# Final layer norm inside the last block's loop, its expert weights split earlier, the routing's tokens split at once, part of the gate's one-hots on ACT

### What is the reference?

```python
# second block: top 2 of 8 experts for every token, hidden size 512
topk_scores, topk_idx = jax.lax.top_k(gate_scores, K)
...
# fourth block: h = _layernorm(x); two of 8 experts for every sample, hidden size 256
logits = jnp.mean(h, axis=1) @ Wr + br            # from these: top_i, top_w for each sample
hid = gelu(h @ W1[e] + b1[e]); y = hid @ W2[e] + b2[e]
out = w[0] * y[0] + w[1] * y[1]
x = x + _layer_norm(out + h, gamma, beta)
```

### What was edited?

The fourth block's 8 weight matrices are read and split once, during the expert stage, and stored; `last_block` reads both parts by GpSimd's queue. `routing` turns both parts of the LSTM's result on PE by matmuls with a rounded identity, sums the columns on PE, and writes the normed tokens straight from the bank as a high part (ACT) and a low part (DVE). `last_block` joins both later stages: one bank for each expert's result, the expert weights applied to the results, then rows minus their mean by matmuls with a centring matrix (identity minus 1/128), moments on DVE, the power -1/2 on POOL, gamma and residual on DVE, one sample behind. In the gate stage, ACT writes 22 of 32 groups of four B tiles, as relu(1 - |lane - place|); the tokens' factors move to the A tiles, and the ring grows from 8 to 16.

```diff
+            act.wait_ge(idn, 2)
+            act.activation(res.identR[:, :], ident[:, :], ACT.Copy).then_inc(idn, 1)
...
-        W = 8
+        W = 16
+        Q = 4
...
+        def by_act(m):
+            return m % 3 != 2
...
+            act.wait_ge(step, PLACED)
+            for m in range(2 * G // Q):
+                if not by_act(m):
+                    continue
+                n = m - m // 3
+                for c in range(m * Q, (m + 1) * Q):
+                    ins = act.activation(away[:, n % 2, c % Q, :], lane[:], ACT.Abs,
+                                         bias=neg[:, c // G, c % G:c % G + 1])
+                ins.then_inc(far, 1)
+                act.wait_ge(far, n + 1)
+                if m >= W // Q:
+                    act.wait_ge(inverted, m * Q - W + Q)
+                s = m * Q % W
+                act.activation(B1[:, s:s + Q, :], away[:, n % 2], ACT.Relu, bias=ones[:, 0:1],
+                               scale=-1.0).then_inc(hot_act, 1)
...
-                dve.tensor_scalar(B1[:, c % W, :], lane[:], lan[:, x, g:g + 1], float(2.0 ** g),
-                                  ALU.is_equal, ALU.mult).then_inc(hot, 1)
-                dve.tensor_scalar(A1[:, c % W, :], block_row[:], blk[:, x, g:g + 1], token[:, 0:1],
+                if not by_act(c // Q):
+                    dve.tensor_scalar(B1[:, c % W, :], lane[:], lan[:, x, g:g + 1], None,
+                                      ALU.is_equal).then_inc(hot_b, 1)
+                dve.tensor_scalar(A1[:, c % W, :], block_row[:], blk[:, x, g:g + 1], token[:, g:g + 1],
...
+                if j % 4 == 0 and 0 <= j // 4 - 2 < E:
+                    r = j // 4 - 2
+                    sp.wait_ge(rlo, r + 1)
+                    sp.dma_start(hsplit[r], parts[:, r % 2].rearrange("p y n -> p (y n)").bitcast(F32))\
+                        .then_inc(rout[r % 2], 16)
+                if j % 4 == 0 and 0 <= j // 4 - 1 < E:
+                    r = j // 4 - 1
+                    sp.dma_start(raw[:, r % 2, :], d["hw"][r]).then_inc(rin[r % 2], 16)
...
+            def last_high(r):
+                act.wait_ge(rin[r % 2], 16 * (r // 2 + 1))
+                if r >= 2:
+                    act.wait_ge(rout[r % 2], 16 * (r // 2))
+                act.activation(parts[:, r % 2, 0, :], raw[:, r % 2, :], ACT.Copy).then_inc(rhi, 1)
...
-            def evac(t):
+            def x_high(t):
                 act.wait_ge(back, t + 1)
-                act.activation(XN[:, cols(t)], ps[2 + t % 2][:, :], ACT.Copy,
-                               accum_out=xsum[:, t:t + 1]).then_inc(kept, 1)
-
-            unrolled(B, [(scale, 2), (deviations, 1), (evac, 3)])
+                act.activation(res.HH[:, cols(t)], ps[1 + t % 3][:, :], ACT.Copy).then_inc(xh, 1)
+
+            unrolled(B, [(deviations, 0), (x_high, 2), (scale, 0)])
...
-            unrolled(B, [(add, 1), (moments, 1), (total, 0), (scales, 1)])
+            def x_low(t):
+                dve.wait_ge(xh, t + 1)
+                dve.tensor_tensor(res.HL[:, cols(t)], ps[1 + t % 3][:, :], res.HH[:, cols(t)].bitcast(F32),
+                                  ALU.subtract).then_inc(xl, 1)
+
+            unrolled(B, [(norm, 0), (x_low, 3), (scales, 0)])
...
+                    pe.matmul(o, res.HL[:, c], res.identR[:, :], start=True, stop=False)
+                    ins = pe.matmul(o, res.HH[:, c], res.identR[:, :], start=False, stop=True)
                 ins.then_inc(turned, 1)
 
             def turn_back(t):
                 pe.wait_ge(normed, t + 1)
-                if t >= 2:
-                    pe.wait_ge(kept, t - 1)
-                for k in range(K):
-                    ins = pe.transpose(ps[2 + t % 2][:, k * P:(k + 1) * P], xt[:, t % R, k, :], res.ident[:, :])
+                if t >= 3:
+                    pe.wait_ge(xl, t - 2)
+                for k in range(K):
+                    ins = pe.transpose(ps[1 + t % 3][:, k * P:(k + 1) * P], xt[:, t % R, k, :], res.ident[:, :])
                 ins.then_inc(back, 1)
-
-            unrolled(B, [(turn, 0), (turn_back, 2)])
+                for k in range(K):
+                    ins = pe.matmul(ps[4][:, t:t + 1], xt[:, t % R, k, :], column[:, :], start=k == 0,
+                                    stop=k == K - 1)
+                ins.then_inc(sumd, 1)
+
+            pe.wait_ge(cst, 1)
+            unrolled(B, [(turn, 0), (turn_back, 1)])
...
-def chosen_experts(nc, ps, res, XN, d, rt):
+def last_block(nc, ps, res, d, rt, hsplit, out):
...
+            def weights(t):
+                for x in range(2):
+                    e = pool.value_load(rt.index[0:1, x * B + t:x * B + t + 1], min_val=0, max_val=E - 1)
+                    if t >= WR:
+                        pool.wait_ge(m2, (t - WR + 1) * F)
+                    pool.dma_start(w[:, t % WR, x].rearrange("p y n -> p (y n)"),
+                                   hsplit[bass.ds(e, 1), :, :].rearrange("o p n -> (o p) n"))\
+                        .then_inc(win[t % WR], 16)
...
+                pool.wait_ge(vard, t + 1)
+                pool.tensor_tensor(inv[:, groups(t)], var[:, groups(t)], minus_half[:, :], ALU.pow)\
+                    .then_inc(rsd, 1)
...
+            def hidden(c):
+                t, q = c // F, c % F
+                b = rt.bias1[:, q, t:t + 1]
+                act.wait_ge(m1, c + 1)
+                if c >= 2:
+                    act.wait_ge(lod, c - 1)
+                act.activation(hf[:, c % 2, :], ps[q][:, :], ACT.Gelu, bias=b).then_inc(hfd, 1)
+                if not high_by_dve(c):
+                    if c >= F:
+                        act.wait_ge(m2, c - F + 1)
+                    act.activation(hH[:, q, :], ps[q][:, :], ACT.Gelu, bias=b).then_inc(hha, 1)
...
+                act.activation(tb[:, t % 2, :], y_bank(t, 1)[:, :], ACT.Identity, bias=rt.bias2[:, t:t + 1],
+                               scale=rt.weight[:, 1, t:t + 1]).then_inc(tbd, 1)
...
+            def low(c):
+                q = c % F
+                dve.wait_ge(hfd, c + 1)
+                if c >= F:
+                    dve.wait_ge(m2, c - F + 1)
+                if high_by_dve(c):
+                    dve.tensor_copy(hH[:, q, :], hf[:, c % 2, :]).then_inc(hhd, 1)
+                    dve.wait_ge(hhd, c // F + 1)
+                else:
+                    dve.wait_ge(hha, act_highs(c) + 1)
+                dve.tensor_tensor(hL[:, q, :], hf[:, c % 2, :], hH[:, q, :].bitcast(F32),
+                                  ALU.subtract).then_inc(lod, 1)
...
+                dve.scalar_tensor_tensor(z[:, t % 2, :], y_bank(t, 0)[:, :], rt.weight[:, 0, t:t + 1],
+                                         tb[:, t % 2, :], ALU.mult, ALU.add).then_inc(zd, 1)
...
+                    ins = dve.bn_stats(stats[:, t * K + k, :], ps[7][:, k * P:(k + 1) * P])
                 ins.then_inc(statd, 1)
                 dve.wait_ge(statd, t + 1)
                 for c in range(t * K, (t + 1) * K):
                     ins = dve.bn_aggr(mean[:, c, :], stats[:, c, :])
                 ins.then_inc(mvd, 1)
-
-            def scales(t):
-                dve.wait_ge(sdd, t + 1)
-                dve.reciprocal(inv[:, groups(t)], dev[:, groups(t)]).then_inc(rsd, 1)
+                dve.wait_ge(mvd, t + 1)
+                dve.tensor_scalar(var[:, groups(t)], mean[:, groups(t), 1], EPS, None, ALU.add).then_inc(vard, 1)
...
+            def by_gamma(t):
                 dve.wait_ge(rsd, t + 1)
-                dve.scalar_tensor_tensor(nmr[:, groups(t)], mean[:, groups(t), 0], -1.0, inv[:, groups(t)],
-                                         ALU.mult, ALU.mult).then_inc(nmd, 1)
-
-            def by_gamma(t):
-                dve.wait_ge(normed, t + 1)
-                if t >= 2:
-                    dve.wait_ge(addd, t - 1)
-                dve.tensor_tensor(zg[:, t % 2], z[:, t % 2], gamma[:].unsqueeze(1).to_broadcast([P, K, P]),
-                                  ALU.mult).then_inc(scaled, 1)
-
-            unrolled(B, [(moments, 0), (by_gamma, 2), (scales, 0)])
+                for k in range(K):
+                    c = t * K + k
+                    ins = dve.scalar_tensor_tensor(zg[:, t % 2, k, :], ps[7][:, k * P:(k + 1) * P],
+                                                   inv[:, c:c + 1], gamma[:, :], ALU.mult, ALU.mult)
+                ins.then_inc(scaled, 1)
+
+            def residual(t):
+                dve.wait_ge(scaled, t + 1)
+                if t >= OR:
+                    dve.wait_ge(stored[t % OR], 16 * (t // OR))
+                dve.tensor_tensor(o[:, t % OR], zg[:, t % 2], res.XT[:, groups(t), :], ALU.add).then_inc(addd, 1)
...
+            for t in range(B):
+                c = t * F
+                if t:
+                    combine(t - 1)
+                low(c + 2)
+                low(c + 3)
+                if t:
+                    moments(t - 1)
+                if t + 1 < B:
+                    low(c + 4)
+                if t:
+                    by_gamma(t - 1)
```

(182 more changed lines are left out.)

162 lines of the change are left out of this document (55 added, 107 removed).

### What does the profiler show before the change?

How to read it: one execution, slowest core, us unless ns; L and a number is a source line. 1 busy time by engine, 2 the same in 40 slices (tenths; PEclk the granted TensorE clock), 3 DMA queues, 4 the chain that set the end, 5 groups by cost and what they waited for, 6 DMA issues and landing times. The chain is left out here.

```text
span 1370.0 us, 17683 instructions
## 1 busy us (share of the span) xinstructions
PE 1011.3 (74%) x4475; PEld 785.5 (57%) x4475; DVE 981.9 (72%) x2645; ACT 822.6 (60%) x1537; POOL 536.8 (39%) x529
## 2 busy tenths in 40 slices
PE   1784758575989999670687888988899935388851
PEld 1563447423878888550576776677887824255631
DVE  7565868895656666352677766877887877499978
ACT  3684857301878888461344447877787746277754
POOL 1354710004757777507777700111222113244424
PEclk9998965555999999885788999999999955599975
DMA  4596012103879888944232200000000000122102
GB/s 194 173 318 245 0 31 63 31 1 96 248 194 248 252 238 256 167 98 117 81 110 81 52 7 1 1 0 1 1 1 1 0 3 1 37 79 77 54 34 92
DMA packets 70099, 126.18 MB, mean 92 GB/s; under 512 B 14512, under 2 KB 51904, under 8 KB 62208
## 3 DMA queue, kind: packets, MB, share of 16 engines
q0 software_dynamic: 17008, 66.08, 17.8%
q1 hardware_dynamic: 53008, 59.14, 13.2%
HBM read 89.80 MB, written 35.39 MB: 91 GB/s over the span
## 5 line engine op out<-in xcount | busy, mean ns | idle before, releaser
L863 POOL DMA_INDIRECT e_xt<-token_rows,slot_token x156 | 159.7, 1024 | 188.9 <-POOLq L90 141.7
L939 DVE TENSOR_TENSOR e_hL<-e_hf,e_hH 128x512 fp32r<-128x512 f32 x156 | 107.9, 692 | 107.5 <-ACT e_hH L897 105.9
L1414 ACT ACTIVATE g_gates<-bank,lb 128x512 f32<-128x512 f32 (+1 forms) x252 | 141.5, 645 | 60.6 <-PE bank L260 56.4
L1390 POOL CAST g_xsL<-HL 128x512 fp32r<-128x512 f32 (+1 forms) x56 | 49.0, 878 | 242.2 <-PE bank L260 175.7
L1089 POOL DMA_INDIRECT f_y<-slot_rows,pos x128 | 124.1, 969 | 39.0 <-issue 39.0
L893 ACT ACTIVATE e_hf<-bank,e_bias 128x512 f32<-128x512 f32 x156 | 107.7, 690 | 20.5 <-PE bank L260 8.0
L258 PE MATMUL bank<-g_xsH,lwL 128*128 128x512 f32 (+1 forms) x204 | 75.4, 370 | 19.4 <-ACT g_xsH L1423 16.4
L1762 POOL TENSOR_TENSOR i_wL<-i_raw,i_wH 128x512 fp32r<-128x512 f32 x32 | 52.7, 1647 | 78.0 <-DVE i_wH L1803 44.3
L897 ACT ACTIVATE e_hH<-bank,e_bias 128x512 fp32r<-128x512 f32 x117 | 80.0, 684 | 0.0
L258 PE MATMUL bank<-e_hH,e_w 128*128 128x512 f32 x156 | 62.9, 403 | 16.7 <-DVE e_hL L939 16.5
L259 PE MATMUL bank<-g_xsL,lwH 128*128 128x512 f32 (+1 forms) x204 | 73.7, 361 | 0.0
(11 more groups left out here) (355 smaller groups left out, 3310.1 us busy)
## 6 DMA issues: line engine op xcount, KB each, us to landing
e_w<-split_parts POOLq DMA_DIRECT2D x39, 1024.0 KB, 5.9
split_parts<-b_parts SPq DMA_DIRECT2D x16, 1024.0 KB, 5.0
slot_rows<-e_yt SPq DMA_DIRECT2D x39, 256.0 KB, 4.4
b_raw<-in_tosplit SPq DMA_DIRECT2D x16, 512.0 KB, 5.9
i_raw<-in_hw SPq DMA_DIRECT2D x64, 128.0 KB, 2.1
XT<-in_x_tm SPq DMA_DIRECT2D x4, 1024.0 KB, 7.9
token_rows<-d_xt SPq DMA_DIRECT2D x16, 256.0 KB, 2.3
out_x<-j_o SPq DMA_DIRECT2D x16, 256.0 KB, 2.0
```

The lines of the kernel that those rows point to most:

```text
L863: pool.indirect_dma_start(out=xt[:, j % XR, k, :], out_offset=None, in_=xs, in_offset=bass.IndirectOffsetOnAxis(ap=res.slot_token[:, c:c + ...
L939: dve.tensor_tensor(hL[:, c % R, :], hf[:, c % 2, :], hH[:, c % R, :].bitcast(F32), ALU.subtract).then_inc(lod, 1)
L1390: pool.tensor_copy(w.shaped(xsL[:, v % XR, 0:w.n]), w.tokens(res.HL, g, c, s).bitcast(F32))\
L1414: ins = act.activation(gates[:, k % GR, gate, 0:w.n], ps[4 * u + gate][:, 0:w.n], ACT.Tanh if gate == 2 else ACT.Sigmoid, bias=res.lb[:, o ...
```

### How long did it take before?

| | before |
|---|---|
| median of 3 | 1372.48 us |
| profiled execution, its own time | 1371.64 us |
| its span in the profile | 1370.0 us |
| mean granted TensorE clock | 0.839 |
| PE busy | 1011.3 us (74%) |
| DVE busy | 981.9 us (72%) |
| ACT busy | 822.6 us (60%) |
| POOL busy | 536.8 us (39%) |

### What did the forecast say?

The prediction took the fourth block as serial stages, its last loop bound by DVE, and the gate stage as limited by ACT. Its sum was 1372.5 - 42 - 8 - 1 + 2, about 1323 us, range 1303 to 1341.

### Faster or slower?

Faster: a run takes 1.4% less time than it did.

| | before | after |
|---|---|---|
| median | 1372.12 us (1369.01 to 1375.47, 4 runs) | 1352.55 us (1346.08 to 1354.67, 4 runs) |
| ratio, 95% interval | | 0.9863 (0.9832 to 0.9894) |
| profiled execution, its time and span | 1371.64, 1370.0 us | 1354.67, 1353.1 us |
| PE, DVE, ACT, POOL busy | 1011, 982, 823, 537 us | 1045, 936, 835, 498 us |

A forecast was written before the change was run, and what follows sets the result against it.

The forecast's parts named there:

- The final norm leaves as a stage: Fourth block: removing the final norm's serial stage saves 58 us, with 5 paid in the loop and 12 behind the last matmul.
- The last loop is bound by DVE, with 6.9 us of work and 0.5 of waits a sample: Loop of the last experts: DVE's period goes from 7.07 to 7.4 us per sample, 5 us more over 16 samples.
- Weights that arrive split save 1.5 us ahead of the last block's first matmul: Start of the last block: weights already split, with Gelu's table loaded, save 1.5 us ahead of the first matmul.
- Routing gains 8 us from turns that run ahead, at more PE work: Routing: removing DVE's 0.92 us wait for the turn cuts the period from 3.85 to 3.3 us, -8 over 16 samples.
- The one-hots gain 1 us: Gate stage: ACT becomes the limit at 2.25 us per group, 22 groups in 50 us, as long as DVE; -1.
- The expert stage loses 2 us to transfers: Expert stage: 6 MB more transfers beside a full PE cost 2 us.
- Nothing else moves: Start to the gate stage, and third graph and LSTMs: forecast difference 0.
- What could make it slower: 128-column turn matmuls at low clock grow routing and loop several us per sample, expert stage stalls: 1385 us; slower 0.02.

### Why was the prediction wrong?

The direction was right and the size was not: 49 us were forecast and 19.6 measured. The main cause of the measured outcome: the stage of the final norm, 58.15 us at the end of the kernel, disappears. Of these, 10.3 us come back in the last loop and 15.0 behind its last matmul, which leaves a gain of 32.9; the one-hots give 9.1 more; routing takes back 10.0, of which 9.7 are its loop, where the column sums moved to PE cost 13; and a collision of DVE and POOL in the first graph takes back 10.8. Of the 32.6 us that the forecast was off in the profiled executions, 19.5 lie in routing, 10.8 in the first graph and 8.1 in the last block; the one-hots, better than forecast by 8.1, hid as much, and that was luck; the rest, 2.3, lies between. The kernels below ran on chips on which the kernel before took 1366 to 1372 us, so single stretches are compared by their traces.

- **The final norm leaves as a stage.** Right in kind. The forecast priced its return at 5 us in the loop and 12 behind it. The tail was 15.0: DVE had the sample before to end first, and the last turn ran at the lower clock (about 0.85 us for each of its four groups of matmuls in place of 0.45).
- **The last loop is bound by DVE, with 6.9 us of work and 0.5 of waits a sample.** This step failed, in the waits and in the sum that it left out. DVE's work was 6.7 us, but its waits were 1.1: 0.43 for PE's turn and 0.64 for ACT's Gelu behind the turn. PE was never summed: 24 matmuls at 0.23 us and a turn of twelve at 1.84 make 7.4, busy 97%, and the period was 7.84. With the residual left out of the turn (0.92 us of PE in place of 1.84) the period fell to 7.22 us, and the last block by 10.8. That shows the turn on the path. Whether PE's full time or DVE's wait for the turn held the period is open, since that run shortens both, and DVE is close behind.
- **Weights that arrive split save 1.5 us ahead of the last block's first matmul.** They didn't: from routing's last moments to the first Gelu it was 29.7 us before and 30.0 after. PE waited 8.9 us for the first weights, which GpSimd's queue begins to load only when the stage does.
- **Routing gains 8 us from turns that run ahead, at more PE work.** This step failed by the most. It took one wait of DVE out and did not sum what goes onto PE at the low clock: 1.7 us for the turn's eight matmuls, 0.9 for the turn back, 1.7 for the column sums, 4.3 in all against DVE's 2.9. The mean period became 4.5 us and the loop went from 58.4 to 68.1. With the sums back on ACT the loop took 55.1 us and the kernel 1337.3, so the sums cost 13 us; without them the change would have won 3.3 us in this loop. With the sums kept on PE but the turn a transpose of a sum made by DVE, it took 65.0: beside the sums, the turn by two matmuls costs 3.1.
- **The one-hots gain 1 us.** ACT does limit them, as forecast. The term was mis-sized: 2.25 us a group came from activations that read f32 and have a scale. Those added read bf16 and have a bias alone; four of them took 1.26 us, not 1.65, and the group 1.92. The stretch gave 9.1 us. Which of the differences makes them shorter was not tried.
- **The expert stage loses 2 us to transfers.** It was 3.2 between the two profiled executions. From the first gather to the last ACT copy of rows, the two traces without the change have 286.7 and 291.6 us and the seven with it 288.0 to 295.6, so these traces don't show a size.
- **Nothing else moves.** It did: the first graph's loop, which the change does not edit, took 9.6 us more. DVE's subtraction and POOL's start within 10 ns of each other at the fourth sample, and which is first there goes with whether DVE needs 0.69 us throughout or 2.9 in every second sample from then on. With POOL made to wait for DVE the loop took 73.9 us, as before the change, and the kernel 1340.1. The Trainium skill, GPSIMD Engine Reference, section 1 (Specifications), says that GpSimd shares its SBUF interfaces with VectorE and contends with VectorE instructions of two SBUF inputs; the trace agrees, with 2.92 us in place of 0.69. Why the race falls against DVE in all six profiles of the changed kernel and its variants that leave it in is open: the added operation and the moved tile are excluded as causes, and other differences of the program weren't tried.
- **What could make it slower.** The forecast did name this: small matmuls at the low clock that make routing and the loop grow by several us a sample, at a chance of 0.02 for a slower kernel. Routing grew by 0.65 us a sample and the last loop by 0.77, so the mechanism was there at a smaller size, and the forecast had next to nothing of it in its sum.

By the Trainium skill, TensorE: Matmul & The Clock Gate, section "Wait — 56ns, not 53.3ns?", back-to-back matmuls of 128 columns start 106.7 ns apart at the lower clock. The turn's eight would take 0.85 us by that figure, an estimate. The trace has 0.21 us between those with the rounded identity, each with a weight load of its own, at a granted clock of 0.50, and 1.7 us for the eight, so here the measurement decides.

### What carries over to other kernels?

When work moves off the engine that is full, sum the engine that receives it, at the clock of that stretch, before taking the wait as won: at the lower clock the column sums, four matmuls of one column for each sample, took as long as the eight of the turn. Fusing a stage into a loop is worth the stage less what the loop's period grows by and one sample's latency behind the end. Compare the untouched stages too: a loop that no edit touched became 13% longer, with two of its engines starting within 10 ns of each other.

### What did the runs show of the hardware?

- In routing's loop the granted clock was 0.50, the lower level of 1.2 GHz, over 68 us in which PE was busy 92%. In the last loop it was 1.00 at 97%.
- A matmul of one column is not small: at the lower clock its records lie 0.2 us apart, as those of 128 columns with the rounded identity do (0.21). Both have a weight load of 0.33 us at the median, which overlaps the next.
- DVE and POOL with two SBUF inputs each: the one that starts later waits for the other. DVE's 0.69 us became 2.92, a little less than POOL's 2.38 and its own; with DVE first or level, POOL's 2.38 became 2.78 to 2.95.
- POOL's power on 128x4 takes 1.01 us. In the last loop DVE doesn't wait for it: it waits 0.64 us for ACT and writes a low part in that time. Behind the last matmuls it waits 1.12 us for it.
